# One of six partial sums of the up stage moved from VectorE to GpSimd

**Trace summary.** How to read it: one execution, slowest core, us unless ns; L and a number is a source line. 1 busy time by engine, 2 the same in 40 slices (tenths; PEclk the granted TensorE clock), 3 DMA queues, 4 the chain that set the end, 5 groups by cost and what they waited for, 6 DMA issues and landing times.

```text
span 3239.8 us, 42212 instructions; the slowest of 8 cores (3211.5 to 3239.8 us)
## 1 busy us (share of the span) xinstructions
PE 3042.1 (94%) x14560; PEld 1396.8 (43%) x14560; DVE 2045.2 (63%) x3202; ACT 705.1 (22%) x1044; POOL 258.5 (8%) x367
## 2 busy tenths in 40 slices
PE   5999979998999999999999999999949989999997
PEld 2444434443444444444444444444414434444443
DVE  1332317666787777877778777787735454566664
ACT  1222213323222222222222222222200000000122
POOL 1000021320000000000000000000000001000111
PEclk9999989999999999999999999999979999999999
DMA  9962383554455554555545555455475584755985
GB/s 160 175 106 51 66 170 137 182 163 104 92 105 101 109 115 93 105 100 110 115 93 105 100 109 116 93 105 100 90 224 178 172 244 172 242 195 171 257 261 182
DMA packets 281632, 450.73 MB, mean 139 GB/s; under 512 B 144976, under 2 KB 210640, under 8 KB 264400
## 3 DMA queue, kind: packets, MB, share of 16 engines
q0 software_dynamic: 49968, 228.71, 34.6%
q1 hardware_dynamic: 231456, 219.32, 22.0%
HBM read 458.56 MB, written 134.22 MB: 183 GB/s over the span
## 4 chain that ended last, share of the span: by engine, by line
PE 87%; DMA 7%; DVE 3%; issue 2%; ACT 1%; POOL 0%; SPq 0%; DVEq 0%; ACTq 0%; POOLq 0%
PE up0a L487 7%; PE up1d L487 7%; PE up1c L487 7%; PE up1a L487 7%; PE up0c L487 7%; PE up0d L487 7%; PE up0a L547 4%; PE up1c L547 3%; PE up1b L487 3%; PE up0b L487 3%; PE up1d L547 3%; PE up0d L547 3%; PE up1a L547 3%; PE up0c L547 3%; DMA wt<-w2c 2%
## 5 line engine op out<-in xcount | busy, mean ns | idle before, releaser
L731 DVE TENSOR_TENSOR w2y<-w2x 128x1024 bf16<-128x1024 bf16 x372 | 254.8, 685 | 0.0
L487 PE MATMUL up0a<-yc,wcmb 128*128 128x512 f16 x1024 | 241.8, 379 | 12.8 <-issue 12.8
L487 PE MATMUL up1a<-yc1c,wcmb 128*128 128x512 f16 x1024 | 242.9, 380 | 2.1 <-DVE yc1c L711 2.1
L835 DVE TENSOR_TENSOR ee<-ee,up0d 128x512 f32<-128x512 f32 x64 | 44.0, 688 | 207.5 <-ACT silu L1093 118.0
L731 DVE TENSOR_TENSOR w2x<-w2y 128x1024 bf16<-128x1024 bf16 x248 | 165.2, 687 | 6.5
L487 PEld LDWEIGHTS up0a<-yc,wcmb 128*128 128x128 bf16 x1024 | 97.9, 98 | 140.9 <-issue 29.2
L487 PEld LDWEIGHTS up1a<-yc1c,wcmb 128*128 128x128 bf16 x1024 | 100.3, 98 | 123.5 <-issue 3.3
L1039 ACT ACTIVATE w2x<-up0b 128x512 bf16<-128x512 f32 x124 | 73.7, 594 | 364.4 <-PE up0b L500 352.8
L1039 ACT ACTIVATE w2x<-up1b 128x512 bf16<-128x512 f32 x124 | 73.7, 594 | 345.6 <-PE up1b L500 345.6
L547 PE MATMUL up0a<-wt,hc 128*128 128x512 bf16 x512 | 124.1, 399 | 16.5 <-DVE wt L874 16.5
L487 PE MATMUL up1d<-yc1r,wcmb 128*128 128x512 f16 x512 | 122.5, 383 | 0.0
(11 more groups left out here) (216 smaller groups left out, 5320.7 us busy)
## 6 DMA issues: line engine op xcount, KB each, us to landing
hr<-hid SPq DMA_DIRECT2D x32, 2048.0 KB, 10.4
wraw<-w1tp POOLq DMA_DIRECT2D x32, 1024.0 KB, 9.0
wraw<-w3tp POOLq DMA_DIRECT2D x32, 1024.0 KB, 8.8
hid<-hst SPq DMA_DIRECT2D x256, 128.0 KB, 3.2
wt<-w2c SPq DMA_DIRECT2D x16, 2048.0 KB, 23.6
w2l<-w2s POOLq DMA_DIRECT2D x62, 512.0 KB, 8.1
w2c<-w2o SPq DMA_DIRECT2D x124, 256.0 KB, 8.2
zz<-acc POOLq DMA_DIRECT2D x48, 512.0 KB, 4.5
```

Of the source, the lines that this page charges most:

```text
L487: mm = t.matmul(bank[:], wt[:, k * 128:(k + 1) * 128], yc[tg][ysel][:, k, :], start=(first and k == 0), stop=(last and k == 7), skip_group ...
L731: v.tensor_tensor(dst[:, :, n % 2, :], src[:, :, 0, :], src[:, :, 1, :], ALU.add if n % 2 == 0 else ALU.subtract).then_inc(s_w2dve, 1)
L835: v.tensor_tensor(ee[:], ee[:], bD[:], ALU.add).then_inc(s_g, 1)
```

**Starting point.**

- median of 3 runs: 3265.62 us (3260.58 to 3289.34)
- the profiled execution's own time: 3241.32 us
- its span, slowest core: 3239.8 us
- spans of the 8 cores: 3211.5 to 3239.8 us
- TensorE busy over the span: 3042.1 us, 94%
- VectorE busy: 2045.2 us, 63%
- ScalarE busy: 705.1 us, 22%
- GpSimd busy: 258.5 us, 8%
- TensorE's share of the chain that ended last: 87%

**Reference program.**

```python
x = L0_attn_x                                   # (4, 4096, 2048) f32
x = _layernorm(x + _L0_attn_ref(x, Ws, Wa, Wo, bo), axis=-1)   # causal attention, output projection
# the feed-forward layer, in which the change lies:
up_gate = jnp.einsum('bsd,hd->bsh', x, W1)      # W1: (8192, 2048)
up_lin = jnp.einsum('bsd,hd->bsh', x, W3)       # W3: (8192, 2048)
hidden = jax.nn.silu(up_gate) * up_lin
hidden = fwht(hidden)                           # Walsh-Hadamard transform over 8192
out = jnp.einsum('bsh,dh->bsd', hidden, W2)     # W2: (2048, 8192)
x = _layernorm(x + out, axis=-1)
```

**Modification.** GpSimd makes the sum c1 = c1 + ee of each half group, which VectorE made before; VectorE makes the other five sums as before, and its wait for ee and c1 goes with the sum. VectorE still waits for s_f ahead of the sum into ca[1], and now also ahead of the step that overwrites ee. GpSimd's sums stand between the loads in its program. Operands, types and shapes stay.

```diff
@@ VectorE, for q in range(128)
                 w2_ops(sl, n0, n0 + 1)
-                v.wait_ge(s_e, q + 1)
-                v.wait_ge(s_c1, q + 1)
-                v.tensor_tensor(c1[:], c1[:], ee[:], ALU.add).then_inc(s_f, 1)
                 w2_ops(sl, n0 + 1, n0 + 2)
                 v.wait_ge(s_f, q + 1)
                 v.wait_ge(s_prod, 7 * q + 4)
@@
                 v.wait_ge(s_prod, 7 * q + 7)
                 v.wait_ge(s_silup, silup_count(q))
+                v.wait_ge(s_f, q + 1)
                 ho, sv = hst[tg], silu[:, tg]
                 v.tensor_tensor(ee[:], ee[:], bD[:], ALU.add).then_inc(s_g, 1)
@@ GpSimd
+            def c1_sum(q):
+                g.wait_ge(s_e, q + 1)
+                g.wait_ge(s_c1, q + 1)
+                g.tensor_tensor(c1[:], c1[:], ee[:], ALU.add).then_inc(s_f, 1)
+
             w2_load(2)
+            c1_sum(0)
             g.wait_ge(s_trpe, 16)
             w_load(1)
             g.wait_ge(s_ycomb, 10)
             w2_load(3)
+            c1_sum(1)
             for r in range(2, 64):
                 g.wait_ge(s_prod, 14 * (r - 1))
                 w_load(r)
                 w2_load(r + 2)
+                c1_sum(2 * r - 2)
+                c1_sum(2 * r - 1)
+            c1_sum(126)
+            c1_sum(127)
```

**After the run.** Slower: a run takes 0.61% more time than it did.

The changed kernel took 3283.16 us as a median, the kernel before 3263.1 us. The ratio of their runs is 1.0061, with a 95% interval of 1.0036 to 1.0087: 12 to 28 us slower. In the profiled execution the span of the slowest core went from 3239.8 us (core 5) to 3282.2 us (core 7).

A forecast was written before the change was run, and what follows sets the result against it. TensorE was taken to bound the up stage; losses of 27 us and 14 us in 32 rounds each made 41 us, less what VectorE finds back, giving 3303 us, range 3254 to 3328.

The forecast's parts named there:

- TensorE bounds the stage: Up stage, 128 half groups: TensorE was busy for 496 of 500 us, VectorE for 395, GpSimd nearly free.
- the head of a round: Up stage: TensorE's first product after an odd half group's weight sums came 0.39 us late; such waits sum to 12.0 us.
- the sum and the butterflies would not run side by side: Between ee and cab: both read two SBUF tiles and run one after the other; side by side, cab starts 0.2 us earlier.
- the size of the delay of cab: From ee to cab: 3.3 us against 2.41, about 0.85 us late, costing TensorE 27 us in 32 rounds.
- a handoff of 0.17 us at either end: Between VectorE and GpSimd around the sum: 0.17 us for each handoff, two at most, read from the gap before w2o.
- the estimate from a 2048-element one: GpSimd's sum of 512 elements: 1.15 us, estimated from 4.59 us for 2048 elements.
- The order that the prediction had assumed: Between ee and cab: ee and two butterflies first, 1.9 us, then the GpSimd sum, 1.15 us, with two handoffs at most.
- the forecast 3.3: Time in us from ee to cab after the change, against 2.41 before.
- the slack of 0.4 us in the other odd half groups: From weight sums' end (1427.85) to next weight load (1428.31): about 0.4 us spare, so 0.45 us lost in 32 rounds, 14 us.

**Why the prediction had the way right and the size wrong.**

The main cause: the GpSimd sum (c1 + ee) and the butterflies that VectorE makes for the transform of W2 hold each other up, so the sum into cab, which reads c1, starts 2.87 us after ee instead of 2.41. In odd half groups the weight sums of the next round stand behind it on VectorE, and TensorE starts that round late: by turns 0.54 and 0.33 us more than before, 27.1 us over the 63 round starts, while the up stage grew by 27.6 us. With the GpSimd sums in odd half groups alone the up stage was 27.5 us longer, as with all of them; with those in even half groups alone it was 1.2 us longer.

- The prediction said that TensorE bounds the stage, and that a shorter list of VectorE pays or costs only at the head of a round. For this change it held. With two butterflies of each odd half group moved behind the weight sums in the kernel before, TensorE's 12 us of waits there went away and the stage became 15.8 us shorter. With the same two moved in the changed kernel, a second place showed: TensorE lost 14.0 us on core 0 at its visits to W2 in even half groups, where cab came later still.
- It said that the sum and the butterflies would not run side by side, which held. Beside butterflies the sum took 1.52 us, without them 1.26, and the butterfly that met it took 1.57 us instead of 0.69. The Trainium skill, page "SBUF — State Buffer", section "Who interferes with whom", states that a VectorE instruction with two SBUF inputs contends with a GpSimd one that reads SBUF, that the port pair which they share is an exclusive lock, and that the order of issue decides which one blocks. The trace of the changed kernel agrees: a butterfly that started 0.50 us after a sum ended 0.55 us after it, so it stood for about 1.02 us. On the order a measurement differs, and it decides: with the two butterflies moved in the changed kernel, 29 sums of core 0 waited for both butterflies of an even half group, though they had started about 0.31 us before the second one. That the shared ports are the reason is argued from the Trainium skill; the runs show that sum and butterflies delay each other, not by what.
- The step that failed is the size of the delay of cab: 0.85 us were forecast, 0.46 measured. The prediction put the sum behind both butterflies and added a handoff of 0.17 us at either end. In the changed kernel the sum waited for the first butterfly only, the second one ended after it, and the handoff back to VectorE passed under that second butterfly. The sum itself was longer than the estimate from a 2048-element one, 1.26 us against 1.15, which is the smaller error and of the other sign.
- The order that the prediction had assumed does exist: with the two butterflies of odd half groups moved in the changed kernel, both butterflies went first in 29 of the even half groups of core 0, and cab came 3.25 us after ee, close to the forecast 3.3. There VectorE had come to ee without idle time; what decides the order was not tried.
- A second term was too large, the slack of 0.4 us in the other odd half groups. It was read as the distance from the end of the weight sums to the next weight load, and that holds time that the start of a round needs anyway: where TensorE did wait before the change, its first product started 0.49 us after the weight sums (1403.00 to 1403.49), and here 0.67 (1427.85 to 1428.52), so the slack was about 0.18 us. A delay of 0.48 us there cost 0.33 on average.
- Together: 0.85 x 32 + 0.45 x 32 = 41 us were forecast, and the round starts show 27.1. For the whole kernel the timing of the slowest core gives 1.0036 to 1.0087, 12 to 28 us, with 20 us in the middle; the whole span of cores 0 to 3 grew by 30.0 us on average. So both fit with the 27, and no part of it is seen to come back after the up stage.

**What to carry to other kernels.**

Work given from VectorE to GpSimd need not be gone from VectorE. Here VectorE was spared a step of 0.60 us for each sum, and in odd half groups it stood still for 1.02 us beside it, as a butterfly met the sum. Before a step is moved to another engine, look for what stands behind its reader in program order; the same delay cost 27 us where the next weights stood behind it and about 1 us where they did not. A wait at the head of a round can be had back by order alone, here 15.8 us of the up stage in the kernel before: the steps that nobody waits for go behind the ones that TensorE waits for.

**What the runs showed of the hardware.**

- A GpSimd sum of two 128x512 f32 tiles took 1.26 us alone, 1.52 us when it met the end of one butterfly, and 2.12 us when two went first. In all three cases it started about 0.2 us after ee ended by the trace (1418.15 against 1417.95 in the changed kernel), so its duration holds its own waiting.
- Both orders of sum and butterflies occurred in one kernel with the same starts: with two butterflies moved in the changed kernel, the sum of an even half group took 1.52 us 32 times and 2.12 us 29 times on core 0.
- TensorE can lose time without a named wait: 0.26 us in a round showed only as a start-to-start distance of 1.98 us where 1.72 is normal. Over the 63 round starts of core 0 in the changed kernel the distances hold 44.5 us beyond 1.72 each, the named waits 32.1.
